# Loading context rows without padding: 125 rows instead of 128 in a two-layer gated attention kernel

## The chip, the core and the metric

The kernel runs on one core of a Trainium2 chip. The metric is the device time of one execution in microseconds, as the median of three runs. The engines are PE (matrix products), DVE, ACT and POOL (elementwise work and reductions) and SP, which only issues transfers. ACT and POOL can issue transfers too. The core's transfers run on 16 DMA engines.

## The reference, cut to what matters

The reference applies four gated residual blocks to `x` (16 batches of 56 tokens, width 128): attention over a context, a small mixture of 16 experts, slot attention over the same context with a GRU cell, and a mixture of 32 experts.

```python
x = x + tanh(g_xattn[0]) * L0_xattn(layernorm(x), ctx_1024, masks, ...)   # 16 heads of 64
x = x + tanh(g_ffn[0])   * L0_ffn(layernorm(x), ...)                      # 16 experts, top 4
x = x + tanh(g_xattn[1]) * L1_xattn(layernorm(x), ctx_1024, ...)          # 3 rounds of slot attention
x = x + tanh(g_ffn[1])   * L1_ffn(layernorm(x), ...)                      # 32 experts, top 2
```

The context `ctx_1024` is 16 batches x 1500 rows x 128 columns, f32. The change touches only how it is loaded. In the first block every group of 8 tokens of a batch attends (all 16 heads at once, 128 query rows) to those blocks of 375 context rows that the mask leaves. In the third block all 1500 rows of a batch serve as keys and as values. Both blocks also need sums over the context: its mean over rows (first block) and each row's sum of squares (third block).

## The kernel before

The context's rows are placed on partitions as 1500 = 125 x 12 (`CP, CC = 125, 12`), and a block of 375 rows as 125 x 3 (`KP, KC = 125, 3`). Partitions 125 to 127 hold nothing that is used. The host pads the arrays `ctx`, `ctx_wide` and `ctx_blk` in device memory from 125 to 128 rows, so every load of them names 128 partitions.

The stages, in order of time:

- **Key statistics** (about 0 to 81 us). SP loads the 16 batches in turn into four buffers `mctx` (line 501, 128 rows of 6,144 bytes). ACT squares a batch (line 769), DVE sums the squares (line 989), POOL and PE form the mean (lines 633, 636, 1437), and beside it PE projects the queries (line 1442). From the fifth batch on SP waits, before a load, until the buffer's last batch has been squared and added.
- **Item loop** (about 81 to 149 us). A plan of items (a tile of 128 query rows and a block of 375 keys) is made on the chip; this input gives 20 items. For item j, SP loads the transposed keys (line 538, buffer `ictxT`) and the mask row (line 539, one partition of 375 bytes) once the scores of item j-2 are done. POOL copies the item's queries and prepares the mask (lines 652, 653). PE forms scores (lines 1471, 1472). DVE takes the maximum and negates it (lines 1070 to 1077). ACT takes exponentials (lines 800, 801). PE transposes the probabilities (line 1488), ACT copies them out of PSUM (line 825), and PE multiplies them by the item's context rows (line 1496). Those rows are the transfer that ACT issues at line 813, 192 KB into one of two buffers `ictx`.
- **First experts** (about 163 to 230 us). During this stage SP loads the first group of 8 batches for the third block: `keysT` (line 562) and `keys` (line 566, 128 rows of 6,192 bytes, from `ctx_wide`).
- **Slot attention** (about 243 to 468 us), in two groups of 8 batches. The second group's keys are loaded inside the first group's last units, pair by pair, as the buffers come free. POOL writes an extra column into `keys` (line 683, `key_rms`) after it has waited for the load.
- **Last experts and the output** (about 468 to 584 us).

Each engine runs its own instructions in order, and all waits are written by hand on semaphores. A transfer adds 16 to its semaphore when it has landed. On PE one turn of the item loop is: transposes of item j (waits for its exponentials), scores of item j+2, transpose of result j-1, then the product at line 1496 (waits for the copy of line 825 and for the row load). On ACT one turn is: the copy of line 825, the load of item j+1's rows, the exponentials of item j+2, and the copy of a result (line 808):

```python
act.wait_ge(pt_mm, j + 1)
act.wait_ge(o_mm, j + 2)
act.copy(PT[:KP].rearrange("p c r -> p (c r)"), ps[:KP, 2, 0:KC * 128]).then_inc(pt_ev, 1)
load_rows(j + 1, 1 - k)
probabilities(j + AHEAD, k)
keep_result(j)
```

Of the kernel before, what the change touches and what calls it, by code (L numbers as in the profile page):

```python
# [15 lines left out]
B, S, D, M = 16, 56, 128, 1500  # L16
# [8 lines left out]
KB, KN = 4, M // 4  # L25
KP, KC = 125, 3
# [11 lines left out]
CP, CC = 125, 12  # L38
GB = 8
# [9 lines left out]
KW = 129  # L49
# [18 lines left out]
def build_program(nc, t):  # L68

    with ExitStack() as ctx:  # L70
        def sb(name, shape, dt=F32):
            return ctx.enter_context(nc.sbuf_tensor(name, shape, dt))

        def sem(name):
            return ctx.enter_context(nc.semaphore(name))
# [108 lines left out]
        region = sb("region", [128, 24 * 2 * F1])  # L184
# [40 lines left out]
        ictx = [carve(KC * 128, w).rearrange("p (c d) -> p c d", c=KC) for w in ("region", "early_rest")]  # L225
# [10 lines left out]
        sg = [carve(HALF, "early") for _ in range(2)]  # L236
        hh = [carve(HALF, "early") for _ in range(2)]

        keys_all = region[:, 0:GB * CC * KW]
        keys = keys_all[:CP].rearrange("p (s c d) -> p s c d", s=GB, d=KW)  # L240
        keysT = region[:, GB * CC * KW:GB * CC * KW + GB * M].rearrange("p (s m) -> p s m", s=GB)
        used["work"] = 0
        A_all = carve(8 * AW, "work")
# [41 lines left out]
        ld_mctx = [sem(f"ld_mctx{k}") for k in range(KEY_BUFS)]  # L285
        ld_itemT = [sem(f"ld_itemT{k}") for k in range(2)]
        ld_item = [sem(f"ld_item{k}") for k in range(2)]
        ld_ffn0 = sem("ld_ffn0")
        ld_keysT = [sem(f"ld_keysT{p}") for p in range(TWO)]
        ld_keys = [sem(f"ld_keys{p}") for p in range(TWO)]  # L290
# [204 lines left out]
        @block.sync  # L495
        def _(sp):
            sp.dma_start(xT[:, :], t["xT"]).then_inc(ld_x, 16)

            def load_batch(dst, b, done):

                sp.dma_start(dst, t["ctx"][bass.ds(b, 1), :, :].rearrange("a p c -> (a p) c")).then_inc(done, 16)

# [9 lines left out]
            for k in range(2, KEY_BUFS):  # L514
                load_batch(mctx[k], k, ld_mctx[k])
# [34 lines left out]
            for g in range(GROUPS):  # L550
                if g:
                    sp.wait_ge(z_pad, 2)
                    rows = xe_dram[0:SLOTS, :].rearrange("(p n) d -> p n d", p=128)
                    sp.dma_start(rows[:, :, 0:D], zero.unsqueeze(1).to_broadcast([128, ST, D])).then_inc(st_zero, 16)
                    sp.dma_start(rows[:, :, D:ROW], nowhere.unsqueeze(2), allow_slow_non_contiguous=True).then_inc(st_zero, 16)
                    sp.dma_start(ys_dram[0:TOP1 * T, :].rearrange("(p n) d -> p n d", p=128),
                                 zero.unsqueeze(1).to_broadcast([128, TOP1 * NT, D])).then_inc(st_zero, 16)
                for p in range(TWO):
                    if g:
                        sp.wait_ge(a_mm, (g * UNITS - TWO + p + 1) * STEPS)  # L560
                    for s in (2 * p, 2 * p + 1):
                        sp.dma_start(keysT[:, s, :], t["ctxT"][g * GB + s]).then_inc(ld_keysT[p], 16)
                    if g:
                        sp.wait_ge(u_mm, (g * UNITS - TWO + p + 1) * STEPS)
                    for s in (2 * p, 2 * p + 1):
                        sp.dma_start(keys_all[:, s * CC * KW:(s + 1) * CC * KW], t["ctx_wide"][g * GB + s]).then_inc(ld_keys[p], 16)

            sp.wait_ge(u_mm, GROUPS * UNITS * STEPS)
            for e in range(0, E1 - EARLY, 4):
# [17 lines left out]
        def _(gp):  # L587
# [40 lines left out]

            with gp.Fori(0, B // KEY_BUFS) as i:
                for k in range(KEY_BUFS):  # L630
                    gp.wait_ge(ld_mctx[k], i * 16 + 16)
                    gp.wait_ge(key_add3, i * KEY_BUFS + (k + 1))
                    gp.tensor_tensor(padd6[:CP, :], mctx[k][:CP, 0:CC // 2 * 128], mctx[k][:CP, CC // 2 * 128:], ALU.add).then_inc(key_add, 1)  # L633
                    gp.wait_ge(key_add, i * KEY_BUFS + (k + 1))
                    gp.wait_ge(key_sum, i * KEY_BUFS + (k + 1))
                    gp.tensor_tensor(padd[k % 2][:CP, :], padd6[:CP, 0:CC // 4 * 128], padd6[:CP, CC // 4 * 128:], ALU.add).then_inc(key_add3, 1)
# [41 lines left out]
            gp.wait_ge(rk_sd, 1)  # L678

            def key_rms(g, p):  # L680
                gp.wait_ge(ld_keys[p], (g + 1) * 32)
                for s in (2 * p, 2 * p + 1):
                    gp.tensor_copy(keys[:, s, :, 128:KW], rms[:, g * GB + s, :].unsqueeze(2)).then_inc(key_col, 1)

# [7 lines left out]
            for p in range(TWO):  # L692
                key_rms(0, p)
# [61 lines left out]
        def _(act):  # L755
# [8 lines left out]
            ln(0)  # L764

            def squares(i, k, b):
                act.wait_ge(ld_mctx[k], i * 16 + 16)
                act.wait_ge(key_ss, b + 1)
                act.activation(msq[k % 2][:CP, :], mctx[k][:CP, :], ACT.Square).then_inc(key_sq, 1)  # L769

# [3 lines left out]
            for f in range(2):  # L774
                for q in range(4):
                    act.wait_ge(fold_mm, 4 * f + q + 1)
                    dst = (G, MO)[f].rearrange("p (m a) j -> p a m j", a=2)[:, q % 2, 4 * (q // 2):4 * (q // 2) + 4, :]
# [32 lines left out]
            def load_rows(j, k):  # L810

                blk = act.value_load(item_blk[0:1, bass.ds(j, 1)], min_val=0, max_val=B * KB - 1)
                act.dma_start(ictx[k], t["ctx_blk"][bass.ds(blk, 1), :, :].rearrange("a p (c d) -> (a p) c d", c=KC)).then_inc(ld_item[k], 16)

            act.wait_ge(items_ok, 1)
            n = act.value_load(item_n[0:1, 0:1], min_val=1, max_val=ITEMS)
# [19 lines left out]
            for j in range(2 * (PAIRS + 1)):  # L836
                p = 128 if j // 2 < PAIRS else F0
# [1018 lines left out]
```

## Time and profile before

| what | value |
|---|---|
| median of 3 runs | 584.53 us (583.64 to 585.99) |
| the profiled execution | 585.99 us, of which 584.3 us is its span |
| PE busy | 483.1 us (83%) |
| DVE busy | 383.1 us (66%) |
| ACT busy | 323.8 us (55%) |
| POOL busy | 220.4 us (38%) |
| bytes moved by DMA | 75.17 MB |
| mean granted TensorE clock | 0.935 of full speed |

A time in a profile is counted from the start of the span. The shares are averages over stages that have different limits, so a transfer is judged by the stage in which it is waited for. The chain of waits is followed back from the last instruction and names, for each moment, the piece of work that everything after it depended on.

### The profile page before, as it was taken

How to read it: one execution, taken by the hardware profiler on the slowest of the kernel's cores; microseconds unless marked ns; L12 is line 12 of the kernel's file. 1: busy time of each engine (PE TensorE's matmuls, PEld its weight loads, DVE VectorE, ACT ScalarE, POOL GpSimd, SP SyncE). 2: the span in 40 equal slices, each digit the busy share in tenths (PEclk: the TensorE clock that was granted, in tenths of full speed). 3: DMA queues.
4: the chain of work that ended last, by engine and by line, in shares of the span. 5: the costliest groups of instructions: out<-in, count | busy, mean ns of one | idle time of the engine just before them, and what ended most of it. 6: DMA issues, size and time to landing. Idle time of an engine off the chain costs nothing.

```text
span 584.3 us, 17811 instructions
## 1 busy us (share of the span) xinstructions
PE 483.1 (83%) x6388; PEld 359.7 (62%) x6388; DVE 383.1 (66%) x1149; ACT 323.8 (55%) x959; POOL 220.4 (38%) x414
## 2 busy tenths in 40 slices
PE   4885989998786999879989989889899486669990
PEld 2522325655752553578878878778788356669980
DVE  0789965767446554578999999998999536013333
ACT  2664854555220222499999998898898322024330
POOL 8392942223220000154544545545445102702331
PEclk9996997999796999999999999999999878969996
DMA  8663643554079921500001795000000496130003
GB/s 335 233 215 121 216 149 97 148 142 121 13 304 418 211 63 37 254 2 3 3 2 33 286 353 190 3 4 4 0 0 1 160 432 281 53 81 20 22 29 108
DMA packets 30564, 75.17 MB, mean 129 GB/s; under 512 B 6668, under 2 KB 22076, under 8 KB 29484
## 3 DMA queue, kind: packets, MB, share of 16 engines
q1 hardware_dynamic: 26060, 62.47, 31.2%
q0 software_dynamic: 1424, 7.81, 3.6%
q10 hardware_dynamic: 3024, 4.13, 2.3%
q8 instruction: 37, 0.61, 0.4%
q14 instruction: 19, 0.16, 0.1%
HBM read 69.85 MB, written 4.54 MB: 127 GB/s over the span
## 4 chain that ended last, share of the span: by engine, by line
PE 36%; DVE 35%; issue 8%; POOL 7%; ACT 5%; DMA 5%; ACTq 1%; DVEq 1%; POOLq 1%; SPq 0%
DVE ps L1195 7%; DVE sm L1206 7%; PE ps L1534 4%; PE ps L1735 4%; PE ps L1442 4%; PE ps L1749 3%; PE ps L1568 3%; POOL work L705 2%; POOL xe_scratch L744 2%; DVE rs L1210 2%; ACT work L857 2%; PE ps L1396 2%; DMA region<-in_ctx_blk 2%; PE ps L1514 2%; DVE nb L1198 1%
## 5 line engine op out<-in xcount | busy, mean ns | idle before, releaser
L857 ACT ACTIVATE work<-ps,nb,rkey 125x56 f32<-125x56 f32 x576 | 173.7, 475 | 3.0 <-DVE nb L1198 2.9
L1617 PE MATMUL ps<-region,work 125*64 125x129 f32 x1152 | 74.2, 277 | 16.8 <-POOL work L705 16.6
L1603 PEld LDWEIGHTS ps<-work,region 128*64 128x64 f32 (+1 forms) x2304 | 74.8, 137 | 6.8 <-issue 3.1
L1603 PE MATMUL ps<-work,region 128*64 128x56 f32 (+1 forms) x2304 | 76.5, 221 | 2.2 <-ACT work L857 1.6
L1617 PEld LDWEIGHTS ps<-region,work 125*64 125x64 f32 x1152 | 62.7, 136 | 23.2 <-POOL work L705 22.4
L705 POOL TENSOR_TENSOR work<-work,rs 125x336 f32<-125x336 f32 x96 | 71.9, 749 | 7.5
L703 POOL TENSOR_TENSOR rs<-rs,rkey 125x6 f32<-125x6 f32 x96 | 19.3, 201 | 99.1 <-DVE rs L1210 99.0
L1206 DVE TENSOR_REDUCE sm<-work 125x6 f32<-125x336 f32 x96 | 47.5, 494 | 2.7 <-ACT work L857 2.7
L1195 DVE TENSOR_REDUCE ps<-ps 125x6 f32<-125x336 f32 x96 | 48.5, 505 | 0.5 <-PE ps L1603 0.4
L1589 PE MATMUL ps<-GI,work 112*64 112x112 f32 (+3 forms) x288 | 35.0, 316 | 7.4 <-DVE work L1219 2.9
L1442 PE MATMUL ps<-xln,folded 128*128 128x448 f32 x64 | 29.9, 592 | 10.1 <-ACT region L784 10.1
L841 ACT ACTIVATE early_w<-ps 128x448 f32<-128x448 f32 (+1 forms) x18 | 9.8, 543 | 43.1 <-PE ps L1534 43.1
L750 POOL DMA_INDIRECT ys_scratch<-folded,yidx x17 | 16.3, 958 | 45.1 <-ACT folded L928 42.3
L633 POOL TENSOR_TENSOR region<-early_w 125x768 f32<-125x768 f32 x16 | 29.0, 1811 | 5.4 <-DMA early_w<-in_ctx 4.0
L769 ACT ACTIVATE region<-early_w 125x1536 f32<-125x1536 f32 x16 | 23.7, 1490 | 12.8 <-DVE sumsq L989 12.8
L989 DVE TENSOR_REDUCE sumsq<-region 125x12 f32<-125x1536 f32 (+1 forms) x16 | 27.7, 1746 | 3.3 <-ACT region L769 3.3
L1534 PE MATMUL ps<-xln,early_w 128*128 128x448 f32 x64 | 29.8, 596 | 0.0
L1442 PEld LDWEIGHTS ps<-xln,folded 128*128 128x128 f32 x64 | 11.3, 197 | 26.8 <-ACT region L784 19.3
L1589 PEld LDWEIGHTS ps<-GI,work 128*64 128x64 f32 (+2 forms) x288 | 15.5, 133 | 18.3 <-DVE work L1254 7.3
L1171 DVE TENSOR_TENSOR early_w<-early_w,ps 128x448 f32<-128x448 f32 (+1 forms) x18 | 11.1, 619 | 23.4 <-ACT early_w L841 23.4
L800 ACT ACTIVATE early_w<-m_before,m_minus 128x1 f32 (+1 forms) x22 | 6.5, 294 | 32.0 <-DVE m_minus L1077 32.0
L1210 DVE RECIPROCAL rs<-sm 125x6 f32<-125x6 f32 x96 | 18.4, 191 | 7.9 <-DVE sm L1206 0.7
(302 smaller groups left out, 1002.0 us busy)
## 6 DMA issues: line engine op xcount, KB each, us to landing
region<-in_ctx_wide SPq DMA_DIRECT2D x16, 774.0 KB, 7.1
early_w<-in_ctx SPq DMA_DIRECT2D x16, 768.0 KB, 4.3
region<-in_w SPq DMA_DIRECT2D x6, 2048.0 KB, 18.4
region<-in_ctxT SPq DMA_DIRECT2D x16, 750.0 KB, 8.8
work<-in_ctxT_blk SPq DMA_DIRECT2D x22, 187.5 KB
early_w<-in_w POOLq DMA_DIRECT2D x1, 4096.0 KB, 12.5
region<-in_ctx_blk ACTq DMA_DIRECT2D x11, 192.0 KB, 2.9
early_w<-in_ctx_blk ACTq DMA_DIRECT2D x10, 192.0 KB, 2.4
```

The costliest lines, as they stand in the source:

```text
L633: gp.tensor_tensor(padd6[:CP, :], mctx[k][:CP, 0:CC // 2 * 128], mctx[k][:CP, CC // 2 * 128:], ALU.add).then_inc(key_add, 1)
L705: gp.tensor_tensor(shares_of(p, a, h), shares_of(p, a, h), bcast(rs[:, a, c], S), ALU.mult).then_inc(a_att, 1)
L857: i = act.activation(shares_of(p, a, h)[:, c, :], ps[:CP, 2 + 2 * a + h, c * S:(c + 1) * S], ACT.Exp, bias=nb[:, a, q:q + 1], scale=rkey[: ...
L989: v.tensor_reduce(sumsq[:, bass.ds(b, 1), :], msq[k][:CP, :].rearrange("p (a c d) -> p a c d", a=1, d=D), AX.X, ALU.add).then_inc(key_ss, 1)
L1195: v.tensor_reduce(mx, ps[:CP, 2 + 2 * a + h, 0:CH * S].rearrange("p (c s) -> p c s", s=S), AX.X, ALU.max).then_inc(a_max, 1)
L1206: v.tensor_reduce(sm[:, a, c], shares_of(p, a, h), AX.X, ALU.add).then_inc(a_sum, 1)
L1210: v.reciprocal(rs[:, a, c], sm[:, a, c]).then_inc(a_rec, 1)
L1442: pe.matmul(ps[:, h, 0:HALF], G[:, b, :], xln[:, half(h)], start=True, stop=True).then_inc(qa_mm, 1)
L1534: mm = pe.matmul(ps[:p, 2 * (j % 2) + g, 0:HALF], w, xln[:, half(h)], start=True, stop=True)
L1589: mm = pe.matmul(out[r0:r1], w[:, r0:r1], x, start=start, stop=stop, **more)
L1603: mm = pe.matmul(ps[r0:r1, 2 + 2 * a + h, c * S:(c + 1) * S], keysT[:, s, c0 + r0:c0 + r1], qT[:, p, a * S:(a + 1) * S], start=True, stop= ...
L1617: mm = pe.matmul(ps[i * COL:(i + 1) * COL, bank, 0:KW], A[:CP, p % 2, i, h, c * S:c * S + COL], keys[:, 2 * p + i, h * CH + c, :], start=( ...
```

## The change

The host no longer pads the three arrays. The loads of a whole batch (`ctx` at line 501, `ctx_wide` at line 566) become two transfers each, one of 112 rows and one of 13 rows. Their semaphores therefore count 32 where they counted 16, or 64 where they counted 32. The row load of the item loop (line 813) stays one transfer and names 125 rows instead of 128. No compute instruction changes.

```diff
             def load_batch(dst, b, done):
-                sp.dma_start(dst, t["ctx"][bass.ds(b, 1), :, :].rearrange("a p c -> (a p) c")).then_inc(done, 16)
+                for p0, p1 in ((0, 112), (112, CP)):
+                    sp.dma_start(dst[p0:p1, :], ctx_b[bass.ds(b, 1), p0:p1, :].rearrange("a p c -> (a p) c")).then_inc(done, 16)
...
                     for s in (2 * p, 2 * p + 1):
-                        sp.dma_start(keys_all[:, s * CC * KW:(s + 1) * CC * KW], t["ctx_wide"][g * GB + s]).then_inc(ld_keys[p], 16)
+                        for p0, p1 in ((0, 112), (112, CP)):
+                            sp.dma_start(keys[p0:p1, s, :, :].rearrange("p c d -> p (c d)"),
+                                         t["ctx_wide"][g * GB + s, p0:p1, :]).then_inc(ld_keys[p], 16)
...
-                    gp.wait_ge(ld_mctx[k], i * 16 + 16)
+                    gp.wait_ge(ld_mctx[k], i * 32 + 32)
...
-                gp.wait_ge(ld_keys[p], (g + 1) * 32)
+                gp.wait_ge(ld_keys[p], (g + 1) * 64)
...
-                act.wait_ge(ld_mctx[k], i * 16 + 16)
+                act.wait_ge(ld_mctx[k], i * 32 + 32)
...
-                act.dma_start(ictx[k], t["ctx_blk"][bass.ds(blk, 1), :, :].rearrange("a p (c d) -> (a p) c d", c=KC)).then_inc(ld_item[k], 16)
+                act.dma_start(ictx[k][:KP, :, :], t["ctx_blk"][bass.ds(blk, 1), :, :].rearrange("a (p c) d -> (a p) c d", c=KC)).then_inc(ld_item[k], 16)
...
-        "ctx": rows128(ctx.reshape(B, CP, CC * D)),
-        "ctx_wide": np.pad(ctx.reshape(B, CP, CC, D), ((0, 0), (0, 128 - CP), (0, 0), (0, KW - D))).reshape(B, 128, CC * KW),
+        "ctx": ctx,
+        "ctx_wide": np.pad(ctx.reshape(B, CP, CC, D), ((0, 0), (0, 0), (0, 0), (0, KW - D))).reshape(B, CP, CC * KW),
-        "ctx_blk": rows128(ctx.reshape(B * KB, KP, KC * D)),
+        "ctx_blk": ctx.reshape(B * KB, KN, D),
```

On SP, in the loop over the later batches of the key statistics, one batch's piece of the queue stood so before (the `mctx` buffers lie in the tile `early_w`; ISA and REGISTER_ALU rows compute addresses):

```order
L526 UNCONDITIONAL_BRANCH
L526 ISA
L501 ISA [waits key_add,key_sq]
L501 DMA early_w<-in_ctx 128x1536
L528 REGISTER_ALU
```

In the changed kernel, whose line numbers here are one higher, the same piece of SP's queue is:

```order
L527 UNCONDITIONAL_BRANCH
L527 ISA
L502 ISA [waits key_add,key_sq]
L502 DMA early_w<-in_ctx 112x1536
L502 ISA
L502 DMA early_w<-in_ctx 13x1536
L529 REGISTER_ALU
```

Each wait is now followed by two transfers instead of one, and nothing else moved.

On ACT, inside the item loop, the row load into the second `ictx` buffer (which lies in `early_w`) and the exponentials behind it stood so before:

```order
L813 ISA
L813 DMA early_w<-in_ctx_blk 128x384
L799 REGISTER_ALU
L800 ISA [waits m_neg]
L800 ACTIVATE early_w<-m_before,m_minus 128x1
```

In the changed kernel (line numbers three higher) the same piece of ACT's queue is:

```order
L816 ISA
L816 DMA early_w<-in_ctx_blk 125x384
L802 REGISTER_ALU
L803 ISA [waits m_neg]
L803 ACTIVATE early_w<-m_before,m_minus 128x1
```

The load keeps its place and its single transfer, and only its number of rows differs.

## Rows read from the trace of the kernel before

**Rows 1.** Page, part 4: the chain that ended last, shares by engine.

```profile
PE 36%; DVE 35%; issue 8%; POOL 7%; ACT 5%; DMA 5%; ACTq 1%; DVEq 1%; POOLq 1%; SPq 0%
```

**Rows 2.** Chain that ended last, 84 to 152 us: start, length, what.

```profile
98.71 2.59 DMA early_w<-in_ctx_blk
...
101.43 0.91 PE ps L1496 x6
102.34 0.33 PE ps L1488 x3
102.67 0.63 PE ps L1471 x2
...
106.03 0.29 ACT work L825
106.34 0.15 ACTq L812
106.70 2.95 DMA region<-in_ctx_blk
...
134.65 3.19 DMA region<-in_ctx_blk
```

**Rows 3.** Groups of line 1496: count, min/median/max ns, first and last start.

```profile
L1496 PE MATMUL ps<-region,work x60: 273/275/421, 91.3 to 144.3; 125*128 125x128 f32 x60
...
L1496 PE MATMUL ps<-early_w,work x60: 273/275/348, 95.4 to 147.0; 125*128 125x128 f32 x60
```

**Rows 4.** DMA queues, 83 to 152 us: packets, MB, share of 16 engines (q10: ACT).

```profile
q1 hardware_dynamic: 2920, 3.85, 22.7%
q10 hardware_dynamic: 3024, 4.13, 19.1%
```

**Rows 5.** Line 813, the row load: landing time, 21 loads.

```profile
DMA to landing us min/median/max: 2.3/2.6/4.9
```

**Rows 6.** Line 812 before a row load; timeline of ACT's copy.

```profile
L812 ACTq TENSOR_LOAD <-region x21: 275/281/300, 80.9 to 145.5; - x21
...
114.61 0.48 ACT L825 COPY work<-ps 125x384 f32<-125x384 f32 x1 [0.18 <-issue]
```

**Rows 7.** Waits, 84 to 152 us: engine, line, releaser, total, times, longest.

```profile
POOL work L652 <- DMA work<-in_kv_blk: 40.4, 19, 3.6
...
PE ps L1471 <- POOL work L653: 2.9, 3, 2.2
```

**Rows 8.** Issue times on SP (ns): line 501; SP's timeline of the second group.

```profile
L501 SPq DMA_DIRECT2D early_w<-in_ctx x16: 332/333/630, 1.3 to 68.2; - x16
...
326.21 0.80 SPq L566 DMA_DIRECT2D region<-in_ctx_wide  x2
327.38 0.86 SPq L562 DMA_DIRECT2D region<-in_ctxT  x2
```

**Rows 9.** Waits of the whole span, then SP's own.

```profile
POOL early_w L695 <- DVE xT L1178: 33.2, 1, 33.2
...
POOL region L683 <- DMA region<-in_ctx_wide: 30.7, 4, 8.4
...
POOL region L633 <- DMA early_w<-in_ctx: 4.0, 2, 2.9
...
SPq L501 <- ACT region L769: 39.0, 10, 11.7
```

**Rows 10.** DMA issues of the page: KB each, median us to landing.

```profile
region<-in_ctx_wide SPq DMA_DIRECT2D x16, 774.0 KB, 7.1
early_w<-in_ctx SPq DMA_DIRECT2D x16, 768.0 KB, 4.3
```

**Rows 11.** Line 683 on POOL, 300 to 420 us: no wait was seen.

```profile
L683 POOL COPY region<-rms x8: 202/230/253, 344.2 to 371.6; 125x12 f32<-125x12 f32 x8
```

**Rows 12.** Stretches: us, busy PE, PEld, DVE, ACT, POOL (counts), PEclk, DMA, GB/s.

```profile
81.00:95.00 14.00, 11.01 (x28) 5.24 (x26) 6.03 (x20) 4.85 (x14) 4.43 (x10) 0.64 0.52 176
95.00:149.00 54.00, 47.50 (x261) 31.28 (x260) 39.17 (x151) 28.90 (x94) 18.21 (x40) 1.00 0.47 130
```

More of the change, by code:

```diff
@@ L237, in build_program @@
         hh = [carve(HALF, "early") for _ in range(2)]
-        keys_all = region[:, 0:GB * CC * KW]
-        keys = keys_all[:CP].rearrange("p (s c d) -> p s c d", s=GB, d=KW)
+        keys = region[:CP, 0:GB * CC * KW].rearrange("p (s c d) -> p s c d", s=GB, d=KW)
         keysT = region[:, GB * CC * KW:GB * CC * KW + GB * M].rearrange("p (s m) -> p s m", s=GB)
@@ L497, in _ @@
             sp.dma_start(xT[:, :], t["xT"]).then_inc(ld_x, 16)
+            ctx_b = t["ctx"].rearrange("b (p c) d -> b p (c d)", p=CP)
             def load_batch(dst, b, done):
-                sp.dma_start(dst, t["ctx"][bass.ds(b, 1), :, :].rearrange("a p c -> (a p) c")).then_inc(done, 16)
+                for p0, p1 in ((0, 112), (112, CP)):
+                    sp.dma_start(dst[p0:p1, :], ctx_b[bass.ds(b, 1), p0:p1, :].rearrange("a p c -> (a p) c")).then_inc(done, 16)
             load_batch(mctx[0], 0, ld_mctx[0])
@@ L1793, in heads @@
         return w.T.reshape(H // 2, 2 * DH, D).transpose(1, 0, 2)
-    def rows128(x):
-        return np.pad(x, ((0, 0), (0, 128 - x.shape[1]), (0, 0)))
     ctx = a["ctx_1024"]
```

## The prediction, made before the changed kernel had run

> **What bounds the kernel now.** I read the chain that ended last first. PE and DVE make up 71% of it and DMA 5% [rows 1], so most transfers are hidden, and a change to transfers can matter only where DMA stands in the chain. Then I read that chain inside the item loop, since the page puts most of the DMA share on the row loads. From 98.7 to 106.7 us it runs: row load 2.59 us, products of line 1496, transposes of line 1488, scores of lines 1471 and 1472, then DVE's maximum and ACT's exponentials, ACT's copy of line 825, the read of the next block's number at line 812, and the next row load [rows 2]. So in this stage a row load releases the product, and the product decides, one loop further on, when another row load starts. Last I read the waits outside the item loop, to see who is ever late for the batch loads.
>
> The item loop holds 20 items: 120 matmuls of line 1496, six an item. Per item it takes about 2.9 us: the even items' matmuls run from 91.3 to 144.3 us, 18 items in 53.0 us, and the odd ones' from 95.4 to 147.0 us [rows 3].
>
> **The change, part by part.**
>
> *The row load with 125 rows (line 813).* The 21 loads wrote 3,024 packets, which is 144 each: one for each of 128 rows, and 16 more, one for each of 16 engines [rows 4]. So 128 rows went out as eight to each engine. 125 rows can't be shared out in equal parts over 16 engines; the only equal parts on 16 engines or fewer are 25 rows on each of five, or everything on one. No row of the trace has a transfer of 125 rows, so the spread is the unknown, and I bound it from both sides. The packets of q10 took 19.1% of 16 engines over 69 us, which is 211 us of engine time, or 10.0 us a load [rows 4]. Over 16 engines that is 0.63 us each. 125 rows hold 9.8 us, and over five engines that is 1.96 us each, 1.33 us more. Over one engine it would be 9.2 us more. If the spread stayed at 16, nothing changes. I take five engines, because every load in this trace was dealt out in equal parts.
>
> [...]
>
> How much later a load lands: now 2.6 us in the median, 2.3 at least [rows 5], though its engines are busy for only 0.63 us each. The rest is the issue, the way there and back, and engines that start one after another, and a part of the added 1.33 us can lie in that last time. I put the lower end at half of it, 0.7 us. The upper end adds a collision: SP's item loads take 22.7% of the engines over the same 69 us, 0.227 x 69 / 20 = 0.78 us per engine and item [rows 4]. They already run beside the row loads, but a load three times as long meets them more often, and most of those 0.78 us could come on top. That makes 0.7 to about 1.9 us. I take 1.1 us, nearer to the plain difference less its hidden part.
>
> What that does to an item. There are two loops through the row load. The long one is the chain above: 8.0 us from one row load to the load three items later, with one load in it [rows 2], so 1.1 us more is 0.37 us an item. The short one goes from a load to the product it releases, through the transposes and the copy of the next item, to the load two items later, because that copy waits for the product in ACT's queue. It is 2.6 + 0.91 (line 1496) + 0.33 (line 1488) + 0.48 (the copy) + 0.28 and some tenths of issue (line 812) [rows 2, 5, 6]. That is about 5.1 us for two items now, under the 5.8 us they take, and about 6.2 us after, 3.1 an item. The long loop, at 2.9 + 0.37 = 3.3 us, stays the larger. Not every item passes it: the chain holds five row loads, the first at 98.7 and the last at 134.7 us [rows 2], with two turns in which the product itself is passed without one. Counting only those five gives 5 x 1.1 = 5.5 us; counting all 19 steps gives 19 x 0.37 = 7.0 us. I take **+6.3 us**. The loop is not hidden by anything: the stage after it starts from its last result.
>
> What queues behind the load: on ACT the transfer is issued and not waited for, so its exponentials do not stand behind it, only PE's product does; on PE, the next transposes and scores stand behind that product. POOL waits 40.4 us in 19 waits for the mask row, and PE waited only 2.9 us in three for POOL [rows 7]. The mask row is one partition, on an engine that the row load may now use longer. That is a second loop with little slack, and it is inside the upper end.
>
> *The batch loads in two parts, key statistics (line 501).* Each issue costs SP 0.333 us [rows 8], 16 more of them. SP waited 39.0 us for ACT in ten of its turns [rows 9], so it has the time. The 13 rows follow the 112 on the same queue while those are still moving (4.3 us to landing [rows 10]), and the engines' work stays at eight rows on 13 engines and seven on three, so the end moves by 0 to 0.33 us. The only one late for such a load was POOL, 4.0 us in two waits [rows 9], at the start, where PE's work goes on without it. Cost: 0, at most 1 us.
>
> *The batch loads in two parts, slot attention (line 566).* First group: POOL waited 30.7 us in four waits for them, and then another 33.2 us for DVE at line 695 [rows 9]. A load that ends a microsecond later shortens the second wait. Second group: two loads are issued in 0.80 us, and the next `keysT` loads 0.37 us after their end [rows 8]. With two more issues these begin up to 0.45 us later, and POOL's copies of line 683 found their loads landed all eight times, from 344.2 us on [rows 11]. The issues went out at 326.21 us, 18 us earlier. Cost: 0. Were that cover gone, it would be 0.4 us for each of four pairs.
>
> *Fewer bytes.* 3 of 128 rows, 2.3% of these transfers. On loads that nobody waits for it is worth nothing. In the row load it is in the 9.8 us above.
>
> **Sum.** The profiled execution took 585.99 us, of which 584.3 us are its span; with +6.3 us it would be 592.3. It lies 1.46 us over the median of the three runs, 584.53, and the change is the same on each, so the forecast for the median is 584.5 + 6.3 = 590.8, rounded to **591.0 us**. With 0.7 us a load the steps give 19 x 0.7 / 3 = 4.4, or 5 x 0.7 = 3.5 us: 588. With 1.9 us the short loop decides, (5.1 + 1.9) / 2 = 3.5 us an item, 0.6 more, 19 x 0.6 = 11.4 us: 596.
>
> **The rivals.**
>
> *The rows still go out over 16 engines,* eight to most and five to the last. Then the row load lands as before, and the time stays at 584.5, give or take 1. For it speaks that no row shows a transfer of a number of rows that 16 doesn't divide spread over fewer engines. Against it, the equal parts of all that is seen. This is the case that ends on the other side. It decides as long as a row load lands within about 0.2 us of its present 2.6.
>
> *Everything on one engine:* 9.2 us more a load. The short loop would be 14.3 us for two items, 7.2 an item, 4.3 more, 19 x 4.3 = 81 us: 666.
>
> [...]
>
> [...]
>
> *Faster:* only if the batch loads bind somewhere and 2.3% fewer bytes shorten them; the waits named above, 4.0 us in all, leave 0.1 us for it.
>
> **How the numbers follow.** Five engines, with 588 to 596 us: 0.77. Sixteen engines: 0.13. The clock falls as well: 0.04. Split loads cost: 0.02. One engine: 0.03. Faster for a reason not seen: 0.01. The range from 586.5 to 597 leaves out the case of 16 engines, one engine, and a little of the rest, just under 2 in 10. About 0.5%, 2.9 us, is what a measurement of this kernel can tell from no change. Slower by more: 0.77 x 0.97 + 0.09 = 0.84; within: 0.14; faster: 0.02.
>
> **What would show it.** The row load: packets of q10 at 125 + 5 = 130 a load, 2,730 in all, if five engines are used, or 141 with 16. Its landing: 3.7 us in the median instead of 2.6. The item loop: 3.2 to 3.3 us an item, with DMA's share of its chain grown and PE's waits at line 1496 on `in_ctx_blk` risen from a few tenths to about 1 us. Key statistics and slot attention: the same lengths within 1 us, SP's line 501 with 32 issues. Wrong would be: the row load lands later but the loop keeps its 2.9 us (then another loop has the slack I don't see), or the loss stands outside 84 to 152 us, or the mask row lands as late as the rows.

## The result, and the profile after

The changed kernel took 600.95 us in the median of four runs (599.32 to 603.02), beside 584.78 us for the kernel before: a ratio of 1.0279, with a 95% interval of 1.0234 to 1.0322. The forecast was 591.0 us with a range of 586.5 to 597. The direction was right, and the loss is two and a half times the forecast one. The profiled execution took 600.12 us with a span of 598.3, so 14.0 us of the loss stand in the two traces.

Where they lie is read off a few fixed points of both traces. The last product of the item loop is the last start of line 1496 (1499 after). The units of slot attention are counted at DVE's line 1219 (1222 after), which starts once in each of the 24 units.

| point | before | after | later by |
|---|---|---|---|
| first scores of the item loop | 83.8 | 83.2 | -0.6 |
| last product of the item loop | 147.0 | 157.3 | 10.3 |
| first unit of slot attention | 256.9 | 267.2 | 10.3 |
| 11th unit | 345.2 | 355.6 | 10.3 |
| 14th unit | 372.4 | 387.0 | 14.6 |
| logits of the last experts | 479.8 | 494.6 | 14.8 |

So there are two losses: about 10.3 us inside the item loop, and 4.2 us between the 11th and the 14th unit, where the second group of batches takes over. Elsewhere nothing over 1 us is lost or won. Counted from its own first scores to its last product, the item loop takes 74.1 us instead of 63.2, 10.9 us more.

**The item loop.** The DMA queues of the changed kernel from 83 to 170 us (packets, MB, share of 16 engines), which answer to [rows 4]:

```profile
q1 hardware_dynamic: 2920, 3.85, 16.6%
q10 hardware_dynamic: 2730, 4.03, 15.3%
```

The row loads wrote 2,730 packets in 21 loads, 130 each: 125 rows and five closing packets. I count one closing packet for each engine, 16 in a load of 128 rows, so five engines carried these. Times agree: in the median load 4.1 of its row packets are on their way at once, averaged over the time they take, where it was 9.1 in the kernel before. The closing packets of q1 do not change: 2,920 is 20 items of 146, which is 128 rows and 16 closings for the keys, and one row and one closing for the mask row, so the mask row uses a single engine in both kernels.

The chain that ended last, 84 to 170 us of the changed kernel (start, length, what), which answers to [rows 2]:

```profile
84.99 2.93 DMA work<-in_kv_blk
...
101.68 4.60 DMA region<-in_ctx_blk
...
106.32 0.93 PE ps L1499 x6
107.25 0.33 PE ps L1491 x3
107.58 0.63 PE ps L1474 x2
...
112.17 4.54 DMA early_w<-in_ctx_blk
...
116.85 0.91 PE ps L1499 x6
...
119.67 3.81 DMA work<-in_kv_blk
...
124.11 0.47 POOL work L656
...
126.48 3.31 DMA work<-in_kv_blk
...
135.44 4.25 DMA region<-in_ctx_blk
...
142.89 3.90 DMA work<-in_kv_blk
...
149.79 3.64 DMA work<-in_kv_blk
```

A row load on the chain now takes 4.25 to 4.60 us instead of 2.5 to 3.2. But five of the eight transfers on this chain are the mask row, `in_kv_blk`, at 2.93 to 3.90 us. In the trace before it was there once:

```profile
85.78 1.83 DMA work<-in_kv_blk
```

POOL's wait is for the keys and the mask row together, and the packets tell them apart by their size, 1,500 and 375 bytes. In all 20 loads inside the loop the mask row's packet is the later one. It starts 2.84 us after its issue in the median, where it started 1.34 us after it before. The last packet of the keys ends 1.60 us after the keys' issue, before 1.63. So the mask row became late, and the keys did not.

The waits say the same (engine, line, releaser, total, times, longest), 84 to 172 us, and answer to [rows 7]:

```profile
POOL work L655 <- DMA work<-in_kv_blk: 52.7, 19, 4.6
...
PE ps L1499 <- DMA early_w<-in_ctx_blk: 6.2, 9, 1.5
...
PE ps L1499 <- DMA region<-in_ctx_blk: 3.5, 6, 0.8
...
PE ps L1474 <- POOL work L656: 3.5, 8, 1.5
```

POOL waits 52.7 us for the mask row instead of 40.4, and PE waits for POOL eight times (3.5 us) where it did three times (2.9 us). PE's own waits for the rows are 6.2 and 3.5 us.

The issue of a row load and the products, answering to [rows 5] and [rows 3] (ns min/median/max, first and last start):

```profile
L816 ACTq DMA_DIRECT2D region<-in_ctx_blk x11: 507/508/575, 81.0 to 155.5; - x11
```

```profile
L1499 PE MATMUL ps<-region,work x60: 273/275/421, 91.6 to 153.5; 125*128 125x128 f32 x60
...
L1499 PE MATMUL ps<-early_w,work x60: 273/275/348, 95.6 to 157.3; 125*128 125x128 f32 x60
```

The issue itself is longer too, 0.508 us where line 813 took 0.340. That alone does not cost: 126 rows, further down, take 0.567 us to issue. Eighteen items take 157.3 - 95.6 = 61.7 us, 3.4 an item.

**The change of groups.** Each stretch of the changed kernel (us, busy PE, PEld, DVE, ACT, POOL, then PEclk, DMA share, GB/s):

```profile
345.00:355.00 10.00, 9.16 (x203) 7.90 (x200) 9.48 (x35) 9.09 (x33) 5.32 (x13) 1.00 1.03 297
355.00:365.00 10.00, 8.80 (x216) 8.12 (x213) 9.41 (x35) 8.65 (x32) 4.79 (x12) 1.00 1.02 299
365.00:375.00 10.00, 7.30 (x138) 7.02 (x136) 7.41 (x26) 6.52 (x24) 4.24 (x10) 0.83 1.00 275
```

```profile
345.00:355.00 10.00, 9.06 (x216) 8.23 (x214) 9.46 (x33) 9.09 (x34) 4.79 (x12) 1.00 0.90 327
355.00:365.00 10.00, 9.35 (x214) 8.45 (x212) 9.45 (x35) 9.09 (x34) 4.79 (x12) 1.00 0.39 153
365.00:375.00 10.00, 8.73 (x191) 7.52 (x186) 9.40 (x33) 9.09 (x34) 5.46 (x14) 1.00 0.01 3
```

The second fence is the kernel before, 10.3 us further on in its work at the same time. After, the engines are full (1.00 and more) for 30 us and move under 300 GB/s. Before, they moved 327 GB/s at a share of 0.90 and were done by 361 us. From 365 to 375 us PE is busy only 7.3 of 10 us. PE's timeline shows the hole (start, length, engine, line, operation, and in brackets the idle time before it):

```profile
363.89 2.25 PE L1606 MATMUL ps<-work,region 128*64 128x56 f32 x71
368.84 0.35 PE L1606 MATMUL ps<-work,region 128*61 128x56 f32 x1 [2.70 <-issue]
```

```profile
377.69 1.78 PE L1606 MATMUL ps<-work,region 128*64 128x56 f32 x56 [1.48 <-issue]
```

PE stands still for 2.70 us between the 71st and the 72nd of a step group's 72 matmuls, inside code in which the program waits for no semaphore; "issue" says that the profile knows no releaser. A second hole of 1.48 us follows. Together they are 4.18 us, and the units lost 4.2. The granted clock of this stretch fell to 0.83 from 1.00: it stood at 0.50 from 368.2 to 371.6 us, from late in the first hole on. The DMA queues of 366.3 to 367.5 us have an instruction load in the middle of the first hole:

```profile
q1 hardware_dynamic: 91, 0.47, 97.7%
q8 instruction: 1, 0.02, 5.3%
```

It lies among keys' packets that keep the 16 engines 97.7% busy. SP's timeline of the same loads, answering to [rows 8]:

```profile
336.56 1.61 SPq L568 DMA_DIRECT2D region<-in_ctx_wide  x4
338.21 0.91 SPq L563 DMA_DIRECT2D region<-in_ctxT  x2
```

The `keysT` loads follow 1.65 us after the start of the wide ones instead of 1.17, and a few tenths of issue do not make 4.2 us. The batch loads of the key statistics and of the first group became late as well, without a loss (whole span, answering to [rows 9]):

```profile
POOL region L686 <- DMA region<-in_ctx_wide: 43.1, 4, 12.0
...
POOL early_w L698 <- DVE xT L1181: 20.7, 1, 20.7
...
POOL region L636 <- DMA early_w<-in_ctx: 14.5, 11, 4.4
```

In the first group POOL waits 12.4 us longer for the loads and 12.5 us less at the wait behind them, the line 695 of before. That is the cover that the prediction named.

### The profile page after: what moved, and what is told of

Its sections match the earlier page's. It is cut to its first block, busy times and chain, and to the rows that moved or that the text cites. A ratio compares the mean times of both kernels' runs of the same rounds, so it can differ in the third digit from the quotient of the medians.

```text
span 598.3 us, 17867 instructions
## 1 busy us (share of the span) xinstructions
PE 486.3 (81%) x6388; PEld 363.2 (61%) x6388; DVE 383.1 (64%) x1149; ACT 323.6 (54%) x959; POOL 220.9 (37%) x414
## 3 DMA queue, kind: packets, MB, share of 16 engines
q10 hardware_dynamic: 2730, 4.03, 2.2%
## 4 chain that ended last, share of the span: by engine, by line
PE 35%; DVE 34%; issue 8%; POOL 7%; DMA 7%; ACT 5%; POOLq 1%; DVEq 1%; ACTq 1%; SPq 0%
DVE ps L1198 6%; DVE sm L1209 6%; PE ps L1537 4%; PE ps L1738 4%; PE ps L1752 3%; DMA work<-in_kv_blk 3%; PE ps L1571 2%; POOL work L708 2%; PE ps L1592 2%; PE ps L1620 2%; POOL xe_scratch L747 2%; DVE sumsq L992 2%; PE ps L1445 2%; ACT work L860 2%; PE ps L1474 2%
## 5 line engine op out<-in xcount | busy, mean ns | idle before, releaser
L1620 PE MATMUL ps<-region,work 125*64 125x129 f32 x1152 | 75.7, 280 | 16.2 <-POOL work L708 16.1
L1606 PE MATMUL ps<-work,region 128*61 128x56 f32 (+1 forms) x2304 | 76.7, 221 | 6.6 <-issue 5.1
L1606 PEld LDWEIGHTS ps<-work,region 128*61 128x61 f32 (+1 forms) x2304 | 74.8, 137 | 11.4 <-issue 7.8
L1620 PEld LDWEIGHTS ps<-region,work 125*64 125x64 f32 x1152 | 64.6, 139 | 22.1 <-POOL work L708 21.4
L655 POOL COPY work<-region 128x128 f32 x22 | 6.9, 313 | 55.2 <-DMA work<-in_kv_blk 52.7
## 6 DMA issues: line engine op xcount, KB each, us to landing
work<-in_ctxT_blk SPq DMA_DIRECT2D x22, 187.5 KB
early_w<-in_w POOLq DMA_DIRECT2D x1, 4096.0 KB, 12.4
region<-in_ctx_blk ACTq DMA_DIRECT2D x11, 187.5 KB
early_w<-in_ctx_blk ACTq DMA_DIRECT2D x10, 187.5 KB
```

The source lines that it names most:

```text
L1606: mm = pe.matmul(ps[r0:r1, 2 + 2 * a + h, c * S:(c + 1) * S], keysT[:, s, c0 + r0:c0 + r1], qT[:, p, a * S:(a + 1) * S], start=True, stop= ...
L1620: mm = pe.matmul(ps[i * COL:(i + 1) * COL, bank, 0:KW], A[:CP, p % 2, i, h, c * S:c * S + COL], keys[:, 2 * p + i, h * CH + c, :], start=( ...
```

## The experiments

All ratios are to the kernel before, run on the same chip in the same rounds, with 95% intervals. Single runs of either kernel spread over some 5 us.

### One part alone

**rows125_only** keeps the whole batch loads and changes only the row load.

```diff
-                act.dma_start(ictx[k], t["ctx_blk"][bass.ds(blk, 1), :, :].rearrange("a p (c d) -> (a p) c d", c=KC)).then_inc(ld_item[k], 16)
+                act.dma_start(ictx[k][:KP, :, :], t["ctx_blk"][bass.ds(blk, 1), :, :].rearrange("a (p c) d -> (a p) c d", c=KC)).then_inc(ld_item[k], 16)
...
-        "ctx_blk": rows128(ctx.reshape(B * KB, KP, KC * D)),
+        "ctx_blk": ctx.reshape(B * KB, KN, D),
```

> The kernel before with one edit: the row load of the item loop names 125 rows of the unpadded array; the batch loads stay whole. Theory (row load on fewer engines): the item loop gets its whole loss, last product near 157 us as in the changed kernel (147.0 before), 130 packets a load, and nothing is lost later: ratio 1.018, about 595 us. Rival (the batch loads disturb the item loop too): under 1.01.

Measured: 1.0165 (1.0112 to 1.0218). The last product comes 12.7 us later relative to the first scores (162.1 - 86.2 against 147.0 - 83.8; the changed kernel lost 10.9 by this count), and from the first unit to the 14th nothing is added.

**split_only** keeps the 128-row load of an item and splits the batch loads.

> The changed kernel with one part undone: the row load names 128 rows of the padded array again; the batch loads stay split into 112 and 13 rows. Theory: the item loop is as before, and about 4 us are lost at the change of groups in slot attention, where the DMA engines stay full for 10 us longer: ratio 1.007, about 589 us. Rival (splitting costs nothing, and the later loss was an after-effect of the item loop): 1.000.

Measured: 1.0027 (0.9999 to 1.0055). Its last product comes at 146.3 us, 0.7 before that of the kernel before, and so do the units up to the 11th (343.4, 1.8 earlier); the 14th comes at 376.3, 3.9 later. So the change of groups costs 5.7 us with the item loop untouched. In this profile the rest of the kernel ran 1.8 us ahead, which hides part of that in the total. The total by itself can't be told from no change, since its interval reaches 1.0: this loss is shown by the place in the trace, where it comes back in every kernel whose wide rows are cut in this way, and not by the ratio of this run.

**after_again** is the changed kernel once more.

> The changed kernel once more, beside the same runs of before as the three others. The item loop's 10 us (rows125_only) and the 5.7 us at the change of groups (split_only) add up to 1.027; if one hides the other, 1.018.

Measured: 1.0286 (1.0215 to 1.0358). Its trace has both losses, 10.5 us in the item loop and 5.0 us between the 11th and the 14th unit, so neither hides the other. The two ratios alone do not show this: 1.0165 and 1.0027 add up to 1.019, less than the whole, and split_padded below (1.0107) costs more than split_only did. That gap was not explained.

### What of the row load counts: rows, layout or engines

**rows125_padded** names 125 rows of the padded array:

```diff
-                act.dma_start(ictx[k], t["ctx_blk"][bass.ds(blk, 1), :, :].rearrange("a p (c d) -> (a p) c d", c=KC)).then_inc(ld_item[k], 16)
+                act.dma_start(ictx[k][:KP, :, :], t["ctx_blk"][bass.ds(blk, 1), 0:KP, :].rearrange("a p (c d) -> (a p) c d", c=KC)).then_inc(ld_item[k], 16)
```

> The kernel before, with the row load naming 125 rows of the array that is still padded to 128 rows. Theory (the count of rows decides the spread): as in the run with the unpadded array, ratio 1.018. Rival (the unpadded layout in device memory is what slows the reads): 1.000.

Measured: 1.0185 (1.0139 to 1.0231). The layout in device memory plays no part that shows.

**rows126_padded** and **rows127_padded** are the same edit with 126 and 127.

> The kernel before, with the row load naming 126 rows. Equal parts exist for 14 engines, nine rows each. [...] Rival (any number of rows other than 128 costs as 125 does): 1.018.

Measured: 1.0008 (0.9979 to 1.0037), with 2,940 packets in 21 loads, 140 each, so 126 rows and 14 closings. One row more than 125, and the loss is gone. The mask row's packet starts 1.27 us after its issue, as early as in the kernel before. In the profiled execution, 3.3 us above its median, the item loop was 2.7 us longer; in the median of ten runs no cost is left.

> The kernel before, with the row load naming 127 rows. The only equal part is everything on one engine. Theory: 128 packets a load, each load's transfer 127 x 65 ns = 8.3 us or more, two items take that plus 3 us, 5.7 us an item: about 50 to 85 us slower, 635 to 670 us. Rival (unequal counts are rounded up over 16 engines): 584 to 588 us.

Measured: 699.39 us, one run. The page of this kernel has this line for the row loads' queue:

```profile
q10 hardware_dynamic: 2688, 4.10, 1.7%
```

That is 128 packets a load, all on one engine. The size was missed, 115 us and not 50 to 85. I had let two loads share the wait as if they ran side by side, but the row packets of the median load go one at a time (1.0 on their way on average), and the next load's follow them. One took 69 ns in the median, and 65 in the kernel before. The packets of q10 took 1.7% of 16 engines over 697.7 us, about 9.0 us a load, and an item takes 8.8 us: the last 18 run from 106.0 to 264.9 us. PE's clock falls too. It was 0.61 of full speed from 84 to 270 us, and the matmuls of line 1496 take 421 ns instead of 275.

**rows_112_13** cuts the row load in two on ACT, 112 and 13 rows, and PE waits for twice the count.

```diff
-                act.dma_start(ictx[k], t["ctx_blk"][bass.ds(blk, 1), :, :].rearrange("a p (c d) -> (a p) c d", c=KC)).then_inc(ld_item[k], 16)
+                for p0, p1 in ((0, 112), (112, KP)):
+                    act.dma_start(ictx[k][p0:p1, :, :], t["ctx_blk"][bass.ds(blk, 1), p0:p1, :].rearrange("a p (c d) -> (a p) c d", c=KC)).then_inc(ld_item[k], 16)
```

> The kernel before, with the row load cut into 112 and 13 rows, so that both use most engines. Theory (spread over engines is what counts): the transfer itself is short again, and the second issue on ACT adds about 0.35 us to ACT's turn and to the landing: ratio 1.003 to 1.008. Rival (a cut load is as bad as a load on five engines): 1.018.

Measured: 1.011 (1.0066 to 1.0154), and in its profile the item loop ends 11.0 us late. That is worse than the expected 1.003 to 1.008. Its trace says why. The profile shows nobody waiting for these loads, and the mask row's packet starts 1.21 us after its issue. What became long is ACT's own turn. First two rows of the kernel before, then the same piece here:

```profile
115.36 0.34 ACTq L813 DMA_DIRECT2D early_w<-in_ctx_blk  x1
115.96 0.29 ACT L800 ACTIVATE early_w<-m_before,m_minus 128x1 f32 x1 [0.88 <-DVE m_minus L1077]
```

```profile
114.35 1.10 ACTq L814 DMA_DIRECT2D early_w<-in_ctx_blk  x2
115.66 0.30 ACT L800 ACTIVATE early_w<-m_before,m_minus 128x1 f32 x1 [1.59 <-issue]
```

Before, ACT had done its issue and waited for DVE. Here it issues for 1.10 us, and the exponentials start behind that without waiting for anybody. From 112.09 to 122.34 us ACT makes three turns, 3.4 us each, where two turns of the kernel before took 2.8 us each (110.40 to 115.96). So the loss of this kernel is ACT's queue and not the transfer. Cutting a small load is no remedy where its issue stands in the queue of a busy engine.

### What of the split batch loads counts: the number of transfers or which rows each takes

Four kernels cut each batch load in two and wait for twice the count, all from padded arrays. split_columns gives each transfer all 128 rows and half the columns:

```diff
-                sp.dma_start(dst, t["ctx"][bass.ds(b, 1), :, :].rearrange("a p c -> (a p) c")).then_inc(done, 16)
+                for h in range(2):
+                    c = slice(h * CC * 64, (h + 1) * CC * 64)
+                    sp.dma_start(dst[:, c], t["ctx"][bass.ds(b, 1), :, c].rearrange("a p c -> (a p) c")).then_inc(done, 16)
```

split_evenodd gives one the even and one the odd partitions, 64 rows each:

```diff
+                for r in range(2):
+                    sp.dma_start(dst[r:128:2, :], t["ctx"][bass.ds(b, 1), r:128:2, :].rearrange("a p c -> (a p) c")).then_inc(done, 16)
```

split_64_64 takes the lower and the upper half; split_padded is the same with 112 in place of 64:

```diff
+                for p0, p1 in ((0, 64), (64, 128)):
+                    sp.dma_start(dst[p0:p1, :], t["ctx"][bass.ds(b, 1), p0:p1, :].rearrange("a p c -> (a p) c")).then_inc(done, 16)
```

The wide rows are cut in the same way in each.

> The kernel before, with each batch load cut into two transfers of all 128 rows and half the columns each: 32 more issues' worth of packets, same engines, same partitions. [...] Rival (issue and count of transfers cost): 1.005.

> The kernel before, with each batch load cut into two transfers of 64 rows: the even partitions and the odd ones. [...] Rival (two transfers in place of one cost as such, by issue or by their own fixed part): the loss of 5.7 us at the change of groups that split_only showed, ratio 1.005 or more.

> [...] Rival (only uneven counts of rows hurt): 1.000.

> The kernel before, with the batch loads cut into 112 and 13 rows, but from arrays that are still padded to 128 rows in device memory. [...] Rival (the unpadded arrays' addresses slow the reads): packets at 236 ns, no loss there, 1.000.

Measured: columns 1.0009 (0.9982 to 1.0035), even and odd 0.9987 (0.9957 to 1.0017), halves 1.0109 (1.0049 to 1.0169), 112 and 13 from the padded array 1.0107 (1.0044 to 1.017). Between the 11th and the 14th unit the last two lose 7.0 and 4.9 us; the first two lose nothing. The share of q1 over the same 70 us (315 to 385) tells why. First the kernel before, then even and odd, then halves:

```profile
q1 hardware_dynamic: 2304, 12.49, 46.8%
```

```profile
q1 hardware_dynamic: 2432, 12.49, 49.2%
```

```profile
q1 hardware_dynamic: 2432, 12.49, 64.7%
```

The same 12.49 MB keep the engines busy for 46.8%, 49.2% and 64.7% of the time, 524, 551 and 725 us of engine time. The packets of 6,192 bytes in the second group say it directly: their median is 236 ns before and 236 ns with even and odd rows, 433 ns with halves, and 374 ns with 112 and 13.

These four exclude the count of transfers (columns and even and odd rows have as many and lose nothing), uneven shares (the halves are even and lose most) and the unpadded layout (these arrays are padded). Even and odd rows and halves are both two transfers of 64 rows each, with 2,432 packets and 12.49 MB in the same 70 us, and they differ only in which rows go into one transfer: 236 ns a packet and nothing lost in one, 433 ns and 7.0 us lost in the other. Why the packets take longer was not shown. The traces record neither which engine carries a row nor where it writes, and each cut changes the rows that are read from device memory together with the partitions that are written.

### Which batch loads

**split_ctx_only** cuts only those of the key statistics, **split_second_group** only the wide rows of the second group (`if g` around the parts).

> The kernel before, with only the batch loads of the key statistics cut into 112 and 13 rows. Theory: packets of 6,144 bytes get slower, but nobody is late for long: ratio 1.000, stage ends within 1 us. Rival (the slow starts of split_padded, 2.4 us later at the first item, come from here): 1.003.

Measured: 0.9992 (0.9966 to 1.0017). No loss anywhere.

> The kernel before, with only the second group's loads of the wide rows cut into 112 and 13 rows. Theory: all of the loss at the change of groups, 5 to 6 us, and nothing before it: ratio 1.009. Rival (the backlog begins in the first group's loads): 1.000.

Measured: 1.0054 (1.0028 to 1.008), with 3.3 us between the 11th and 14th unit. So the second group's loads alone make most of the loss, while they run beside PE. The other 2.4 us of split_only may be scatter, since the changed kernel itself lost 4.2 and 5.0 us there in its two traces; this was not pursued.

### Why a late row load is dear, and two kernels that take it off

**rows_on_sp** moved the row load to SP, which waits for the product two items back and then loads the keys three items on.

> A candidate to beat both: the kernel before with 128-row loads, but SP issues each item's rows, as soon as the product two items back has freed the buffer, ahead of the next keys; ACT loses its issue and its read of the block's number. Theory: a row load then starts 0.9 us earlier in its loop and the long loop no longer passes through ACT's copy; item loop 2 to 5 us shorter, ratio 0.992 to 0.997. Rival (SP's queue becomes the bound: its keys wait behind a wait for the product): 1.000 to 1.01.

Measured: 1.1969 (1.1892 to 1.2045). My ordering is at fault; whether the idea would pay with another one was not tested. SP's waits (engine, line, releaser, total, times, longest):

```profile
SPq L544 <- PE ps L1507: 108.7, 19, 6.0
```

The keys of item j+3 stood behind a wait for the product of item j. PE forms the scores of j+3 just before the product of j+1, so load, mask and scores came into line between two products. A part of the 115 us is the clock, which was 0.56 of full speed from 84 to 270 us.

**deep_rows** gives the rows four buffers, and ACT loads item j+2 where it loaded j+1. **deep_rows125** is the same with 125 rows.

```diff
-            with act.Fori(0, (n + 1) // 2) as i:
-                for k in range(2):
+            with act.Fori(0, (n + 3) // 4) as i:
+                for k in range(4):
...
-                    load_rows(j + 1, 1 - k)
+                    load_rows(j + AHEAD, (k + AHEAD) % 4)
```

> The kernel before with four buffers for an item's rows instead of two: ACT issues the load of item j+2, not j+1, at the same place of its turn, and every engine's item loop holds four items a turn instead of two (20 items either way). The load then has a whole item more. Theory (in the kernel before the row load lies on the item loop's chain): PE's waits for the rows go and the item loop gets 1 to 4 us shorter, ratio 0.993 to 0.999. Rival (the mask row's loop is as long): 1.000.

Measured: 0.9991 (0.9964 to 1.0019). Two more buffers for the rows win nothing, so another loop was about as long.

> The same four buffers, with 125 rows a load on five engines as in the changed kernel. Theory (the late landing costs only because the loop waits for it): the load of 4.3 us is covered, item loop within 2 us of the kernel before, ratio 0.997 to 1.004. Rival (what costs is the load's crowding of five engines, which delays the mask row and the keys): a good part of the 1.0165 stays, 1.008 or more.

Measured: 1.0203 (1.0174 to 1.0232). With the rows' landing covered by a whole item more, the loss is all still there. The chain of deep_rows125 in the item loop, by line, 84 to 158 us, shows what took its place:

```profile
by line: DMA work<-in_kv_blk 41.9%; PE ps L1476 17.6%; issue 7.4%; POOL work L657 6.5%; PE ps L1477 5.7%; SPq L541 5.2%; PE ps L1501 4.2%; POOLq L653 3.9%; PE ps L1482 2.5%; PE ps L1493 1.8%; POOL work L656 1.4%; SPq L542 0.8%; POOLq L656 0
```

41.9% of it is the mask row's transfer, nine loads of 3.0 to 3.8 us, and no row load is left on it. So the loss does not need a row load that is waited for. The mask row has one engine, and it is late when the rows use five: its packet starts 1.34 us after its issue in the kernel before and 2.84 us in the changed one, with 126 rows 1.27. In deep_rows125 it is 1.70 us in the median and up to 3.20, the late ones standing on the chain. The traces do not name the engine of a packet, so that it is one of the rows' five is inferred from this delay. The keys show none: in deep_rows125 their last packet ends 1.55 us after the issue, in deep_rows 1.58.

**deep_all** and **deep_all125** give the keys and the mask row four buffers as well, so that SP loads them when the scores of item j-4 are done.

```diff
-            def load_item(j, k):
+            def load_item(j, k, done=None):
...
-                sp.wait_ge(s_mm, j + 1)
+                if done is not None:
+                    sp.wait_ge(s_mm, done)
...
+            with sp.Fori(0, (n + 3) // 4) as i:
+                for k in range(4):
+                    load_item(sp.snap(i * 4 + (k + 4)), k, i * 4 + (k + 3))
```

> The kernel before with four buffers for an item's rows and four for its transposed keys and mask row: each transfer has two items' more time than before (keys and mask) or one more (rows). Theory: no transfer lies on the item loop any more, the waits of POOL for the mask row go, and the item loop (chain: DMA mask row 6% and PE, DVE, ACT in turn) gets up to 4 us shorter: ratio 0.992 to 0.999. Rival (scores, maximum and exponentials alone set the pace): 0.998 to 1.001.

Measured: 0.9904 (0.9866 to 0.9941), 579.93 us in the median. It beats both kernels.

> The same deep buffers for everything, and row loads of 125 rows on five engines. Theory (the row load crowds the low engines and so delays the keys and the mask row, and that delay is what is waited for): with the keys and the mask loaded two items earlier the crowding is covered, ratio to the kernel before at most 1.003, against 1.020 with deep rows alone. Rival (the five engines are short of time as such, about 3 us an item): 1.015 or more stays.

Measured: 0.996 (0.9934 to 0.9985), 583.14 us in the median. The five engines still carry 130 packets a load, and the kernel is no slower than the kernel before. Against deep_all, the same kernel with 128 rows, 125 rows still cost 3.2 us, about 0.6%, where they cost 2.1% between deep_rows125 and deep_rows. So the earlier keys and mask took away most of the loss, about three quarters by the medians. The wait that bounded the loop is replaced, as the waits of deep_all125 show for 84 to 165 us (line 666 is the old 652):

```profile
POOL work L666 <- PE ps L1489: 32.2, 17, 2.3
```

POOL now waits for PE's scores and hardly for a transfer. What the remaining 3.2 us are was not looked into.

## Why the prediction missed

Its reading of the stage held: the item loop is where the row load is waited for, five engines carried the 125 rows, and the loss there began and ended with the loop. Three steps failed.

**The term of the row load was mis-sized.** The prediction took 1.1 us later a load, 3.7 us to land, and +6.3 us in all. Over all 21 loads a row load landed 1.4 us later in the median, 4.0 us after its issue, and the three on the chain took 4.46 us on average where the five before took 2.89, 1.6 us more. I had subtracted a hidden part of the 1.33 us. Nothing was hidden: the last packet of a row load ends 3.55 us after the issue, where it ended 2.22 us after it in the kernel before, and that is 1.33 us. From the first row packet's start to the last one's end a load took 1.11 us in the median before, where each engine had 0.63 us of them, and 2.51 us after. The loop lost 10.3 us.

**A second loop was left out of the sum.** The prediction put the loss on the two loops through the row load, and the mask row only into the upper end. In its list of signs it said that it would be wrong if the mask row landed as late as the rows. It came close, with 2.9 to 3.9 us on the chain against 4.3 to 4.6. More time for the rows alone recovers nothing (deep_rows125, 1.0203); more time for the rows and for keys and mask recovers most of it (deep_all125, 0.996 against 0.9904 for deep_all). So the mask row's loop carries the whole loss by itself once the row load is off the chain. In the changed kernel both loops are on the chain, and the sum had priced only the first. It would be luck to mend it by size alone: 1.6 us a load in the prediction's long loop, over 19 steps, gives 10.0 us, the right loss by way of a chain on which only three row loads stand. Whether the row load's loop would cost anything with the mask row early was not run.

**The batch loads in two parts were costed at nothing.** "The engines' work stays at eight rows on 13 engines and seven on three" took it that a row costs its engine the same in any cut. The count of packets fits those shares, 154 for each wide load: 112 rows with 16 closings and 13 rows with 13. But a packet of the second group's wide loads took 376 ns in the median instead of 236. The engine time of q1 from 315 to 385 us rose from 524 to 680 us in the changed kernel (60.7% of 16 x 70, its line below), and the second group's loads kept the engines full for 30 us. That lost 4.2 us where the prediction had 0. The named cover, 18 us ahead of POOL's copies, held; what was not covered was something the prediction had not listed, PE itself in the middle of a group of matmuls.

```profile
q1 hardware_dynamic: 2384, 12.34, 60.7%
```

**The rivals.** Sixteen engines: excluded by the 130 packets. One engine: not for 125 rows, but for 127. The clock: 0.98 of full speed from 95 to 163 us, so no stretch of note in the item loop. The split loads' own cost was given 0.02. It came, in slot attention, and not in the key statistics, where the run with only those cut shows nothing (0.9992).

**What stays open.** That PE's holes are late instruction loads was not tested by a run of its own, and the traces do not say which engine such a load is for. For it speaks that six traces (after, after_again, split_only, split_64_64, split_padded, split_second_group) have such a hole at a matmul of this line, and in each PE resumed some 1.4 to 1.6 us after the end of an instruction load that had gone out among the keys' packets. Open too is why a packet of a wide load takes 236 ns when its transfer holds all rows, or the even or the odd ones, and about 360 to 433 ns when it holds a block of them.

## What to carry to other kernels

A transfer's number of partitions was here a choice of how many engines work (16 for 128 rows, 14 for 126, five for 125, one for 127, by the closing packets), and a few padded rows can be the cheapest part of a load: 126 rows cost nothing here, 125 cost 1.7%, 127 cost 19%. When a large transfer is cut in two while the engines are full, cut by columns or by even and odd rows, which cost nothing here, and not into blocks of partitions. And when a load is made heavier for some engines, look for the smallest transfer that may share them and is waited for. Here more lead for the heavy load alone brought back nothing, and more lead for the keys and the small one as well brought back most of it.

## What the runs showed of the hardware that I had not expected

- A transfer of 125 rows goes out on five engines, of 126 on 14, of 127 on one (130, 140 and 128 packets a load), and the issue on ACT takes longer with it: 0.340 us for 128 rows, 0.508 for 125, 0.567 for 126, 0.453 for 127.
- The same bytes in the same number of transfers took 551 us of engine time when cut into even and odd partitions, and 725 us when cut into halves.
- A one-row transfer started 1.5 us later after its issue (2.84 us instead of 1.34) when a 187.5 KB load beside it went out on five engines instead of 16.
- PE stood still for 2.55 to 3.65 us among the matmuls of a step group while key loads kept the engines busy, in each of the six traces just named. No such hole without a releaser over 1 us, from 335 to 383 us, is in before, split_evenodd, split_columns, rows125_only or deep_all.
